# New orders of the steps on five engines in a local-attention stage

**Trace summary.** How to read it: one execution, slowest core, us unless ns; L and a number is a source line. 1 busy time by engine, 2 the same in 40 slices (tenths; PEclk the granted TensorE clock), 3 DMA queues, 4 the chain that set the end, 5 groups by cost and what they waited for, 6 DMA issues and landing times. The chain is left out here.

```text
span 698.2 us, 12879 instructions; the slowest of 8 cores (680.6 to 698.2 us)
## 1 busy us (share of the span) xinstructions
PE 572.1 (82%) x4860; PEld 273.7 (39%) x4860; DVE 481.2 (69%) x799; ACT 339.2 (49%) x886; POOL 290.9 (42%) x349
## 2 busy tenths in 40 slices
PE   4798877999678877999876186884589999999997
PEld 2463353555344434454534054452012222222445
DVE  3268986878549599797874182876579798893204
ACT  2111533566345475457657061112057877768861
POOL 7059684999778688889792020000000000000000
PEclk9899998999999999999999597677569999999999
DMA  8931299654852655847788949002720000000000
GB/s 244 282 99 46 65 213 213 173 151 127 184 146 51 178 141 133 192 119 191 211 192 148 160 121 221 3 1 78 157 66 1 3 1 2 1 1 2 1 2 30
DMA packets 50293, 75.95 MB, mean 109 GB/s; under 512 B 7340, under 2 KB 37044, under 8 KB 50228
## 3 DMA queue, kind: packets, MB, share of 16 engines
q1 hardware_dynamic: 44328, 71.03, 41.4%
q10 hardware_dynamic: 5904, 4.10, 1.9%
HBM read 42.43 MB, written 24.25 MB: 96 GB/s over the span
## 5 line engine op out<-in xcount | busy, mean ns | idle before, releaser
L711 POOL TENSOR_TENSOR ks<-ks,kT 128x512 f32<-128x512 f32 x168 | 206.8, 1261 | 66.3 <-PE PSa L802 33.5
L1592 ACT ACTIVATE c_pr<-ps_s 128x1024 f32<-128x1024 f32 x128 | 126.8, 1031 | 58.5 <-PE ps_s L1470 58.0
L1611 DVE TENSOR_REDUCE mx<-ps_m 128x1 f32<-128x512 f32 x202 | 121.3, 681 | 22.9 <-PE ps_m L387 22.9
L1129 DVE TENSOR_TENSOR ks<-PSa,kT 128x512 f32<-128x512 f32 x184 | 115.1, 678 | 24.4 <-PE PSa L802 22.8
L802 PE MATMUL PSa<-ks,qs 128*32 128x512 f32 x704 | 98.4, 609 | 8.3 <-DVE ks L1129 6.6
L1485 PE MATMUL ps_o<-c_pr,c_vg 128*32 128x256 f32 x1024 | 82.3, 395 | 1.0 <-ACT c_ou L1583 1.0
L387 PE MATMUL ps_m<-ks,qs 48*128 48x512 f16 x202 | 60.1, 417 | 17.6 <-DMA ks<-k_d 11.2
L1078 ACT ACTIVATE attn<-PSa,red 128x44 f32<-128x44 f32 x192 | 53.9, 310 | 27.1 <-DVE red L1267 27.1
L1085 ACT COPY a<-PSa 128x512 f32<-128x512 f32 x64 | 34.8, 590 | 52.7 <-PE PSa L911 52.7
L911 PE MATMUL PSa<-ident,own 128*128 128x128 f32 x256 | 37.8, 296 | 25.5 <-DMA own<-skew 25.2
L1204 DVE TENSOR_REDUCE mx<-PSa 128x1 f32<-128x512 f32 x54 | 33.9, 679 | 32.0 <-PE PSa L387 32.0
(11 more groups left out here) (172 smaller groups left out, 877.6 us busy)
## 6 DMA issues: line engine op xcount, KB each, us to landing
skew<-band SPq DMA_DIRECT2D x64, 256.0 KB, 6.2
own<-skew SPq DMA_DIRECT2D x64, 256.0 KB, 4.2
tail_room<-in_W SPq DMA_DIRECT2D x16, 256.0 KB, 8.1
tail_room<-in_W2T SPq DMA_DIRECT2D x16, 256.0 KB, 9.2
tail_room<-vr SPq DMA_DIRECT2D x12, 256.0 KB, 5.2
vb_d<-vb SPq DMA_DIRECT2D x4, 544.0 KB, 5.4
...
```

The source lines that it names most:

```text
L711: pool.tensor_tensor(prod_p[:, n % RING, :], qT[:, c, :], kT[:, c, col:col + CH], ALU.mult).then_inc(prod_p_ready, 1)
L1129: dve.tensor_tensor(prod_d[:, n % RING, :], PS[:, Q_BANK[c], :], kT[:, c, col:col + CH], ALU.mult).then_inc(prod_d_ready, 1)
L1592: act.activation(pr[:, kt % PR_RING, 2 * pair:2 * pair + 2, :], s_pair(n), ACT.Exp, scale=exp_scale).then_inc(p_ready, 1)
L1611: dve.tensor_reduce(mx[:, x, t, m, chunk:chunk + 1], m_bank(slot_of(n)), AX_X, ALU.max).then_inc(m_read, 1)
```

**Starting point.**

| what | value |
| --- | --- |
| median of 3 runs | 725.5 us (720.07 to 731.43) |
| profiled execution | 699.95 us; span of its slowest core 698.2 us |
| busy in the span | PE 82%, DVE 69%, ACT 49%, POOL 42% |
| start of the chain that ended last | 484.90 us, the load of the last keys |
| PE busy, 0 to 50 us | 35.46 us of 50 |
| PE busy, 50 to 350 us | 44.04, 40.74, 39.65, 45.54, 42.51, 45.92 us of 50 each |
| PE busy, 350 to 500 us | 25.85, 39.18, 31.93 us of 50 each |

**Reference program.**

```python
x = x + local_attn(layernorm(x))   # (2, 2048, 256), 16 heads of 16
x = x + ffn(layernorm(x))          # 8 groups of 512 tokens: two matrices each, no activation between
x = x + full_attn(layernorm(x))    # rotary, softmax over all keys
x = x + ffn(layernorm(x))

def local_attn(x):                 # 44 keys for each token: offsets 0 to 40, 128, 96, 384
    q, k, v = heads(x @ w_qkv)
    scores = sum(q[t] * k[t - off] * (1 + scale_embed)) / 4 + pos_bias
    attn = softmax(where(t >= off, scores, min))
    return (sum(attn * v[t - off]) * if_gain) @ w_out
```

**Modification.** The five strings that give each engine's order are replaced; steps, instructions and waits in them stay, and a few names that did nothing are gone. At the start VectorE and TensorE take products ahead of most fold steps. The skew transfers, which went out and in unit by unit, go out in pairs and come in in pairs. "load_keys.0" moves up, from behind the read of unit 3 of the last chunk to behind the write of unit 2, so that the reads of units 2 and 3 stand behind it. On TensorE "ahead.0" moves to behind the FFN of chunk 2, before "turn.2"; 14 "ahead" steps stand behind the last "turn" where there were 20. The diff is cut; GpSimd and ScalarE are reordered in the same way, ACT's part being left out here.

```diff
 SP_ORDER = """
...
-    3:load_v96.0 2:load_tail.0 2:skew_out.5 2:skew_in.5 2:skew_out.6 3:load_v64.0 2:skew_in.6 2:skew_out.7 2:skew_in.7
-    2:load_angles.0 3:load_v96.1 3:skew_out.0 3:skew_in.0 1:store_values.0 3:skew_out.1 3:load_v64.1 3:skew_out.2 3:skew_in.1
-    3:skew_in.2 3:skew_out.3 3:skew_in.3 3:load_keys.0 3:skew_out.4 3:load_tail.0 3:skew_in.4 3:skew_out.5 3:skew_in.5
-    3:skew_out.6 3:skew_in.6 3:skew_out.7 3:load_angles.0 3:skew_in.7 2:store_values.0 3:load_keys.1 3:store_values.0
...
+    2:load_tail.0 3:skew_out.0-1 2:load_angles.0 3:skew_in.0-1 3:load_v96.1 3:skew_out.2 3:load_keys.0 3:skew_out.3
+    3:skew_in.2-3 3:skew_out.4-5 3:skew_in.4-5 3:load_v64.1 1:store_values.0 3:skew_out.6-7 3:skew_in.6-7 3:load_tail.0
+    3:load_angles.0 3:load_keys.1 2:store_values.0 3:store_values.0
...
 PE_ORDER = """
-    -1:mean.0 0:h_mean.0 -1:var.0 0:h_var.0 -1:back.0 0:h_back.0 -1:k.0 -1:k.1 -1:v.0 -1:v.1 0:norm.0 0:k.0 0:fold.0 0:q.0
-    0:v.0 0:fold.1 0:v.1 0:fold.2 0:products.0-2 0:k.1 0:products.3 0:q.1 0:products.4-5 0:fold.3 0:products.6 0:fold_out.0
-    0:products.7 0:fold.4 0:products.8-9 0:fold.5 0:products.10 1:h_mean.0 0:products.11 0:fold.6 0:logits.0 0:products.12
...
-    3:products.16 3:logits.2 2:turn.7 3:products.17 2:pv.7 3:products.18 3:logits.3 2:y.0 2:y.1 3:turn.0 3:products.19
-    2:t_mean.0 3:products.20-21 3:pv.0 3:products.22 2:t_var.0 3:turn.1 3:products.23 2:t_back.0 3:logits.4 3:pv.1 2:ffn.0
-    2:ffn.1 3:turn.2 3:logits.5 3:pv.2 2:t_mean.1 3:turn.3 3:ahead.0 3:logits.6 2:t_var.1 3:ahead.1 3:pv.3 3:ahead.2
-    2:t_back.1 2:qk.0 3:turn.4 3:logits.7 3:ahead.3 2:qk.1 3:pv.4 3:ahead.4 3:turn.5 2:values.0 3:pv.5 2:values.1 3:turn.6
-    3:ahead.5 3:y.0 3:pv.6 3:ahead.6 3:turn.7 3:ahead.7-8 3:pv.7 3:ahead.9 3:y.1 3:ahead.10 3:t_mean.0 3:ahead.11-12
-    3:t_var.0 3:ahead.13-15 3:t_back.0 3:ahead.16 3:ffn.0 3:ffn.1 3:ahead.17 3:t_mean.1 3:ahead.18-19 3:t_var.1 3:ahead.20-21
-    3:t_back.1 3:qk.0 3:ahead.22 3:values.0 3:qk.1 3:values.1 3:ahead.23-26
+    -1:mean.0 0:h_mean.0 -1:var.0 0:h_var.0 -1:back.0 0:h_back.0 -1:k.0-1 -1:v.0-1 0:norm.0 0:k.0 0:q.0 0:fold.0-1
+    0:products.0 0:fold.2-3 0:products.1-2 0:fold_out.0 0:products.3 0:v.0 0:products.4 0:v.1 0:products.5-6 0:k.1
+    0:products.7 0:q.1 0:products.8-10 1:h_mean.0 0:products.11 0:fold.4 0:logits.0 0:products.12 0:fold.5-6 0:products.13
...
+    3:products.14-15 2:turn.6 3:logits.2 3:products.16 2:pv.6 2:turn.7 1:values.0-1 2:pv.7 3:products.17-19 2:y.0
+    3:products.20-21 3:logits.3 3:products.22-23 2:y.1 3:turn.0 2:t_mean.0 3:pv.0 2:t_var.0 3:turn.1 3:logits.4 3:pv.1
+    2:t_back.0 2:ffn.0 3:logits.5 2:ffn.1 3:ahead.0-2 3:logits.6 3:turn.2 3:pv.2 3:turn.3 2:t_mean.1 3:ahead.3 3:pv.3
+    3:ahead.4 3:logits.7 3:ahead.5 2:t_var.1 3:ahead.6 2:t_back.1 3:ahead.7 3:turn.4 2:qk.1 3:pv.4 3:turn.5 3:pv.5 3:ahead.8
+    2:values.0-1 3:ahead.9 3:y.0 3:ahead.10 3:turn.6 3:ahead.11 3:pv.6 3:ahead.12 3:turn.7 3:ahead.13 3:pv.7 3:ahead.14 3:y.1
+    3:t_mean.0 3:t_var.0 3:ahead.15 3:t_back.0 3:ffn.0 3:ahead.16-17 3:ffn.1 3:t_mean.1 3:ahead.18 3:t_var.1 3:ahead.19
+    3:t_back.1 3:ahead.20 3:values.0 3:ahead.21-23 3:qk.1 3:ahead.24-25 3:values.1 3:ahead.26
 """
...
 DVE_ORDER = """
...
-    0:fold.0 0:fold.1 0:fold.2 0:fold.3 0:gain.0 0:products.0-5 1:h_add.0 0:products.6-9 0:fold_out.0 0:fold.4 0:fold.5
-    0:fold.6 0:fold.7 0:products.10-13 1:h_center.0 0:products.14 0:soft.0 0:products.15-16 0:weights.0 0:products.17
...
-    3:t_center.0 3:ahead.11-14 3:t_inverse.0 3:ahead.15 3:t_normalise.0 3:ahead.16 3:update.0 3:t_add.1 3:ahead.17
-    3:t_center.1 3:ahead.18-20 3:t_inverse.1 3:ahead.21 3:t_normalise.1 3:ahead.22 3:rotate.2 3:rotate.3 3:rest.2 3:ahead.23
-    3:rest.3 3:ahead.24-26
+    0:products.0-2 0:fold.0-3 0:products.3-4 0:fold_out.0 0:fold.4-5 0:products.5-10 0:gain.0 0:fold.6 1:h_add.0
+    0:products.11-12 0:fold.7 0:products.13 0:soft.0 0:products.14-15 1:h_center.0 0:soft.1 0:products.16 0:weights.0-1
...
+    3:ahead.7 2:rotate.2-3 2:rest.2-3 3:ahead.8-14 3:add.0 3:t_center.0 3:t_inverse.0 3:t_normalise.0 3:ahead.15-17
+    3:update.0 3:t_center.1 3:ahead.18 3:t_inverse.1 3:ahead.19 3:t_normalise.1 3:ahead.20-23 3:rotate.2 3:ahead.24
+    3:rotate.3 3:rest.2-3 3:ahead.25-26
```

More of the change, by code:

```diff
@@ L121 @@
-    2:load_angles.0 3:load_v96.1 3:skew_out.0 3:skew_in.0 1:store_values.0 3:skew_out.1 3:load_v64.1 3:skew_out.2 3:skew_in.1
-    3:skew_in.2 3:skew_out.3 3:skew_in.3 3:load_keys.0 3:skew_out.4 3:load_tail.0 3:skew_in.4 3:skew_out.5 3:skew_in.5
-    3:skew_out.6 3:skew_in.6 3:skew_out.7 3:load_angles.0 3:skew_in.7 2:store_values.0 3:load_keys.1 3:store_values.0
+    0:fold_load.0-4 1:load_head.0 0:fold_load.5-11 0:load_v96.0 0:skew_out.0-1 0:load_v64.0 0:load_v96.1 0:load_v64.1
+    0:skew_in.0 0:fold_load.12 2:load_head.0 0:skew_in.1 0:fold_load.13 0:skew_out.2-3 0:fold_load.14 0:skew_in.2-3
@@ new lines @@
+    0:fold_load.15 0:skew_out.4-5 1:load_v96.0 0:skew_in.4-5 1:load_v64.0 0:skew_out.6-7 0:skew_in.6-7 0:load_tail.0
+    1:skew_out.0-1 1:skew_in.0-1 0:load_angles.0 1:skew_out.2-3 3:load_head.0 1:skew_in.2-3 1:load_v96.1 1:skew_out.4-5
+    1:skew_in.4 1:load_v64.1 1:skew_in.5 1:skew_out.6 1:load_tail.0 1:skew_out.7 1:skew_in.6 2:load_v64.0 1:skew_in.7
+    2:load_v96.0 2:skew_out.0-1 2:skew_in.0-1 2:load_v96.1 2:load_v64.1 2:skew_out.2 0:store_values.0 2:skew_out.3
+    1:load_angles.0 2:skew_in.2-3 2:skew_out.4-5 2:skew_in.4-5 3:load_v96.0 3:load_v64.0 2:skew_out.6-7 2:skew_in.6-7
@@ L124 @@
+    2:load_tail.0 3:skew_out.0-1 2:load_angles.0 3:skew_in.0-1 3:load_v96.1 3:skew_out.2 3:load_keys.0 3:skew_out.3
+    3:skew_in.2-3 3:skew_out.4-5 3:skew_in.4-5 3:load_v64.1 1:store_values.0 3:skew_out.6-7 3:skew_in.6-7 3:load_tail.0
+    3:load_angles.0 3:load_keys.1 2:store_values.0 3:store_values.0
 """
 POOL_ORDER = """
-    0:products.0-17 0:far.0 0:products.18-19 0:far.1 0:products.20-23 1:products.0-1 0:far.2 1:products.2 0:far.3
-    1:products.3-4 0:far.4 1:products.5-7 0:far.5 1:products.8 0:far.6 1:products.9-12 0:far.7 1:products.13-15 1:far.0
@@ L128 @@
[L128 to L132, removed]
+    0:products.0-19 0:far.0-1 0:products.20-23 1:products.0-3 0:far.2 1:products.4 0:far.3 1:products.5-11 0:far.4-5
@@ L133 @@
+    1:products.12-16 0:far.6 1:products.17-18 0:far.7 1:products.19-21 1:far.0-1 1:products.22-23 2:products.0-3 1:far.2
+    2:products.4-5 1:far.3 2:products.6-9 1:far.4 2:products.10-11 1:far.5 2:products.12-15 1:far.6 2:products.16-17 1:far.7
+    2:products.18-22 2:far.0 2:products.23 2:far.1 3:products.0-2 2:far.2 3:products.3 2:far.3 3:products.4-7 2:far.4-5
+    3:products.8-12 2:far.6 3:products.13 2:far.7 3:products.14-18 3:far.0 3:products.19-23 3:far.1-7
 """
 PE_ORDER = """
-    -1:mean.0 0:h_mean.0 -1:var.0 0:h_var.0 -1:back.0 0:h_back.0 -1:k.0 -1:k.1 -1:v.0 -1:v.1 0:norm.0 0:k.0 0:fold.0 0:q.0
@@ L136 @@
-    0:v.0 0:fold.1 0:v.1 0:fold.2 0:products.0-2 0:k.1 0:products.3 0:q.1 0:products.4-5 0:fold.3 0:products.6 0:fold_out.0
-    0:products.7 0:fold.4 0:products.8-9 0:fold.5 0:products.10 1:h_mean.0 0:products.11 0:fold.6 0:logits.0 0:products.12
-    1:h_var.0 0:products.13 0:fold.7 0:products.14-15 0:logits.1 0:fold_out.1 0:products.16-17 1:h_back.0 0:fold.8 0:fold.9
-    0:logits.2 1:k.0 0:fold.10 0:fold.11 0:logits.3 0:products.18-19 0:turn.0 1:q.0 0:products.20-23 0:pv.0 0:logits.4
-    1:products.0 0:turn.1 1:products.1 1:v.0 0:pv.1 0:fold_out.2 1:products.2 0:turn.2 0:logits.5 1:v.1 0:pv.2 1:products.3
@@ L161 @@
-    3:t_back.1 3:qk.0 3:ahead.22 3:values.0 3:qk.1 3:values.1 3:ahead.23-26
+    -1:mean.0 0:h_mean.0 -1:var.0 0:h_var.0 -1:back.0 0:h_back.0 -1:k.0-1 -1:v.0-1 0:norm.0 0:k.0 0:q.0 0:fold.0-1
+    0:products.0 0:fold.2-3 0:products.1-2 0:fold_out.0 0:products.3 0:v.0 0:products.4 0:v.1 0:products.5-6 0:k.1
+    0:products.7 0:q.1 0:products.8-10 1:h_mean.0 0:products.11 0:fold.4 0:logits.0 0:products.12 0:fold.5-6 0:products.13
+    0:logits.1 0:fold.7 0:products.14-15 0:fold_out.1 0:logits.2 1:h_var.0 0:products.16 0:fold.8-10 0:products.17 1:h_back.0
@@ new lines @@
+    0:products.18 0:logits.3 1:k.0 0:products.19 1:q.0 0:products.20-23 0:fold.11 0:turn.0 1:products.0 0:pv.0 0:logits.4
+    1:products.1-2 0:turn.1 1:v.0 1:products.3 0:pv.1 1:v.1 0:logits.5 1:k.1 1:products.4-5 0:fold_out.2 0:logits.6
+    1:products.6 1:q.1 0:turn.2 1:products.7 0:pv.2 0:turn.3 0:fold.12 0:pv.3 2:h_mean.0 1:products.8-11 0:fold.13 0:logits.7
+    0:fold.14 1:products.12 0:fold.15 2:h_var.0 0:fold_out.3 1:products.13 0:turn.4 1:products.14 0:pv.4 1:logits.0 0:turn.5
+    1:products.15 2:h_back.0 0:pv.5 1:products.16 2:k.0 1:products.17 1:logits.1 2:q.0 1:products.18 0:turn.6 1:products.19
@@ new lines @@
+    0:pv.6 1:logits.2 0:turn.7 1:products.20 0:pv.7 1:products.21 0:y.0-1 2:v.0 1:logits.3 0:t_mean.0 1:products.22-23
+    1:turn.0 2:v.1 1:logits.4 0:t_var.0 1:pv.0 2:products.0-1 1:turn.1 2:products.2-3 0:t_back.0 1:pv.1 2:k.1 2:products.4-5
```

(86 more changed lines are left out.)

**Forecast.** TensorE was taken to bound the local stage, so only its standing still could shrink. Savings summed to 19 to 23 us, about 70% was counted, 15 us, giving likeliest 711 us, range 695 to 726 us.

**After the run.** Change in run time: -4.3%.

The changed kernel takes 675.0 us (median of 10 runs, 667.96 to 692.47) against 717.2 us for the kernel before in the same series; the ratio is 0.957, with a 95% interval of 0.951 to 0.963, so about 31 us less. The profiled execution took 676.65 us (699.95 before). Medians of times are over all executions, and some executions, more of them of the kernel before, had one half of the chip at a lower clock and took longer; ratios leave those out, which is why the gain is put at 31 us and not at the 42 us between the two medians. Stretches of a trace are given as the median of the eight cores.

The account below looks back on a forecast made before the run.

Parts of the forecast that it names:

- TensorE bounds the local stage: Local stage: TensorE busy about 43 us of every 50 between 50 and 350 us; only its standing still can go.
- The load of the keys: TensorE's 19.1 us wait at the first "ahead": issuing the key load earlier was to save 8 to 12 us.
- I give it 5 us: Skew transfers: pairing overlaps two writes and two reads, saving 5 us of TensorE's 55.1 us wait for skewed tiles.
- the wait for skewed tiles: TensorE's waiting for skewed tiles, read from the profile as 55.1 us, of which pairing was given 5 us.
- The sum of 19 to 23 us: Whole change: key load, pairing, start and last tail together were to save 19 to 23 us of standing still.
- cut to 70%: Whole change: about 70% of the sum was counted, 15 us, since closed gaps often open behind the next wait.
- The start (3 us): Start of the kernel: products ahead of the folds were to save some 3 us.
- The 3 us for fewer "ahead" steps in the last tail: Latency chain of the last tail: fewer "ahead" steps were to save another 3 us.
- The forecast's way to a slower time: Pair's first read waits for second unit's weights; two more units behind key load add 18 us: about 740 us.

**Why the prediction was wrong.**

The prediction was 711 us (695 to 726); the kernel took 675.0 us, so the direction was right and the size half of what came. The main cause of the outcome is that TensorE, busy for most of the local stage, stood still for 62.4 us instead of 92.7 us up to the load of the last keys, 30.3 us less. 17.4 us of it were won in the middle, which here is the stretch from 100 us to the write of the first unit of the last chunk (unit 24, counted from 0 to 31) at 312 us, by the computing engines' orders, and 10.3 us behind the load of the keys, by the transfers' order. Neither order brings the gain alone: the new transfers in the old computing orders made the kernel 25 us slower, and the new computing orders with the skew transfers one by one and the load at its old place took 0.99 of the old kernel's time (0.975 to 1.005).

- That TensorE bounds the local stage and that only its standing still could be won was right. From the last keys' load to the end the slowest cores of the two kernels take 213.3 and 213.5 us.
- The load of the keys was put at 8 to 12 us. This was right, at the upper end: with only that load put back to its old place the last keys were issued 12.0 us later. Two more units then come behind the load, and TensorE does 666 instead of 533 matmuls there on core 0, but it does them in time in which it had stood still.
- The step that failed is the middle, "I give it 5 us", which brought 17.4 us. It was sized as a saving by paired transfers on one wait. The pairs won little there: with the skews put back one by one the middle's idle time was 14.9 us, against 12.4 with pairs and 29.8 before. Without the pairs the last keys' load was issued 11.3 us later; of TensorE's idle time 2.5 us came back in the middle and 7.6 us behind it, where TensorE's list has hardly any products left to fill the trips. The new orders of the computing engines won the middle: with the skews one by one and the load late its idle time was still 13.6 us in the median, though on two of the eight cores it was 32.0 and 30.6 us. The prediction read the computing orders only at the start, at the load and in the tail.
- Nor was the wait for skewed tiles the thing to size. Its 55.1 us counted the matmuls' 25.2 us and the weight loads' 29.8 us for the same tiles. And with that wait taken away from the old kernel, the idle time of the middle stayed at 28.7 us, in part because the wait of chunk 0's tail for its merged weights grew behind it. Taking away both won 7.2 us, neither alone any to speak of in the median. The new orders won 17.4 us in the same stretch; which waits the other 10 us come from stays open.
- The sum of 19 to 23 us was cut to 70%, since "a gap closed here often opens behind the next wait". That is what the wait for skewed tiles did when it alone was taken away; for the whole change it was wrong, as the idle time fell by 30.3 us, more than the uncut sum.
- The start (3 us) brought 0.6 us: idle time in the first 100 us was 20.1 before and 19.5 us after. The 3 us for fewer "ahead" steps in the last tail were not measured apart.
- The forecast's way to a slower time, that a pair's first read waits for the second unit's weights, cost nothing here: between 100 us and the write of unit 24 SP stood 24 to 48 us in front of writes whose weights were not made (33 to 43 us in the old kernel), and TensorE waited at most 5.6 us for skewed tiles on any core. The new VectorE order puts many units' weights close together ("weights.0-1"). With the new transfers in the old computing orders that wait grew to 99.6 us on one core, where it had been 41.1 us, some of it in front of a pair's second write, and the kernel took 739.8 us. About half of that kernel's delay has another cause: 17.8 of 35.0 us are there already when SP has stood at the load of chunk 0's tail until the merged weights are written.

The engines' fixed order is what makes all these waits count. The Trainium skill, page "TensorE: Matmul & The Clock Gate", section "Step-by-step: what each phase is for", says that matmuls stay in program order and only weight loads are pulled ahead; the trace agrees: in the old kernel TensorE ran no matmul for 4.33 us ahead of the transposes that started at 178.57 us, although the operand of the output projection behind them had been written by 170.81 us; the projection started at 180.33 us.
